# Shared feed-forward steps of 512 columns in a fused attention and mixture-of-experts layer

### What is the reference?

```python
x = x + _layernorm(attn(_layernorm(x)))          # chunks of 128 tokens, 16 heads of 16, gated group norm, @ Wo
h = _layernorm(x)                                # T = 4096 rows
top_logits, top_indices = jax.lax.top_k(h @ router_w, 2)
scores = softmax(top_logits)
# each row goes through its two experts: (silu(g) * u) @ w2[e], with g, u = split(row @ w1[e]), INTER = 512
shared = silu(h @ w_gate) * (h @ w_up) @ w_down  # w_gate, w_up: 256 x 1024, w_down: 1024 x 256
x = x + _layernorm(combined + shared)
```

### Which lines change?

It joins two pieces of 128 columns into one step of 512: a bank now holds the gate products of two column blocks, or the up products, in place of a gate and an up product. Silu, multiplication, rounding and low part then each take 128x512 elements, four times a unit instead of eight times 128x256. The gate bank is free after the silu, the up bank after the multiplication. In the last unit the down products of both row tiles collect in two other banks, a quarter of the inner columns at a time; its second row tile is evicted into a buffer of its own. GpSimd's wait for all shared stores stands after the gather of the sixth tile, not ahead of the gather of the fourth. The places at which every engine does its pieces, and much of the work between them, are put in another order; of that only examples are shown. The squares of the group norm now go into the buffer oT, with one more wait.

```diff
-        sg = fb("sg", [P, 2, 2 * C])
+        sg = fb("sg", [P, 2, 4 * C])
...
+        def is_last(unit):
+            return isinstance(unit, int) and unit == UNITS - 1
...
-                sp.dma_start(shared_d[bass.ds(unit * 2 * C + i * C, C), :], ysh[:, :]).then_inc(shared_out, 16)
+                sp.dma_start(shared_d[bass.ds(unit * 2 * C + i * C, C), :], (y if is_last(unit) and i == 1 else ysh)[:, :]).then_inc(shared_out, 16)
...
             def piece(unit, parity, p):
                 if p == "split":
                     return
-                n = unit * PIECES + p
-                bank = FB[p % 2]
-                if not (isinstance(n, int) and n < 2):
-                    pe.wait_ge(piece_free, n - 1)
+                if p >= 8 and is_last(unit):
+                    for q in range(4 if p == 8 else 0):
+                        pe.wait_ge(act_lo, unit * 4 + q + 1)
+                        for i in range(2):
+                            tok = slice(i * C, (i + 1) * C)
+                            last = product((A2, A3)[i][:, 0:D], [([aT[:, a, j, tok] for a in range(2)], [wDn[:, a, j, :] for a in range(2)])
+                                                                 for j in (2 * q, 2 * q + 1)], q == 0, q == 3)
+                            if q == 3:
+                                last.then_inc(piece_ready, 1)
+                    return
+                bank, used = FB[p % 2], unit * 5 + p // 2
+                if not (isinstance(used, int) and used < 1):
+                    pe.wait_ge(piece_free[p % 2], used)
...
                     for half in range(2):
-                        cols = slice(half * SHARED + p * P, half * SHARED + (p + 1) * P)
+                        first_col = p % 2 * SHARED + (p // 2 * 2 + half) * P
+                        cols = slice(first_col, first_col + P)
...
-                    nc.scalar.activation(sg[:, p % 2, :], FB[p % 2][:, 0:2 * C], ACT.Silu, scale=s(C_F)).then_inc(piece_act, 1)
+                    nc.scalar.activation(sg[:, p // 2 % 2, :], FB0[:, :], ACT.Silu, scale=s(C_F)).then_inc(piece_free[0], 1)
                 else:
-                    act.wait_ge(shared_out, (unit * 2 + p - 7) * 16)
-                    nc.scalar.activation(ysh[:, :], FB[p % 2][:, 0:D], ACT.Copy, scale=s(C_FD), accum_out=y_mean).then_inc(piece_free, 1)
-                    act.wait_ge(piece_free, unit * PIECES + p + 1)
-                    nc.scalar.activation(ysh[:, :], ysh[:, :], ACT.Identity, scale=-float(D), bias=y_mean).then_inc(y_centred, 1)
+                    bank = (A2, A3)[p - 8] if is_last(unit) else FB[p % 2]
+                    dst, mean = (y, last_mean) if is_last(unit) and p == 9 else (ysh, y_mean)
+                    if dst is ysh:
+                        act.wait_ge(shared_out, (unit * 2 + p - 7) * 16)
+                    nc.scalar.activation(dst[:, :], bank[:, 0:D], ACT.Copy, scale=s(C_FD), accum_out=mean).then_inc(piece_free[p % 2], 1)
+                    act.wait_ge(piece_free[p % 2], unit * 5 + 5)
+                    nc.scalar.activation(dst[:, :], dst[:, :], ACT.Identity, scale=-float(D), bias=mean).then_inc(y_centred, 1)
...
             def piece(unit, p):
-                if p != "split" and p < 8:
-                    dve.wait_ge(piece_act, unit * 8 + p + 1)
-                    nc.vector.scalar_tensor_tensor(sg[:, p % 2, :], FB[p % 2][:, 2 * C:], s(C_FU), sg[:, p % 2, :],
-                                                   ALU.mult, ALU.mult).then_inc(piece_free, 1)
+                if p in (1, 3, 5, 7):
+                    q = p // 2
+                    dve.wait_ge(piece_ready, unit * PIECES + p + 1)
+                    dve.wait_ge(piece_free[0], unit * 5 + q + 1)
+                    nc.vector.scalar_tensor_tensor(sg[:, q % 2, :], FB1[:, :], s(C_FU), sg[:, q % 2, :],
+                                                   ALU.mult, ALU.mult).then_inc(piece_free[1], 1)
...
+                odd(0)
+                even(0)
                 if "attend" in on and c == 2:
                     pe.wait_ge(decayed, 4 * t)
                     pe.wait_ge(stage_sum, 3 * b + 3)
...
-                even(0)
-                odd(0)
                 even(1)
...
-            pool.wait_ge(shared_out, 16 * CHUNKS + 16)
-            pool.wait_ge(tables_ready, 3)
-
             def tile_slot(j, i, m):
                 if has(j, 3):
                     gather(j + 3, i + 3, m)
                 if has(j, -3):
                     k = (i - 3) % 4
+                    if isinstance(j, int) and j == 3:
+                        pool.wait_ge(shared_out, 16 * CHUNKS + 16)
+                        pool.wait_ge(tables_ready, 3)
```

### What does the profiler show before the change?

How to read it: one execution, slowest core, us unless ns; L and a number is a source line. 1 busy time by engine, 2 the same in 40 slices (tenths; PEclk the granted TensorE clock), 3 DMA queues, 4 the chain that set the end, 5 groups by cost and what they waited for, 6 DMA issues and landing times.

```text
span 996.4 us, 27786 instructions
## 1 busy us (share of the span) xinstructions
PE 891.0 (89%) x7892; PEld 634.9 (64%) x7893; DVE 691.2 (69%) x1907; ACT 577.7 (58%) x1282; POOL 570.4 (57%) x548
## 2 busy tenths in 40 slices
PE   3676999999999999999999977799999999999960
PEld 1344767777777867777777756466666666666640
DVE  4678889798889888888888976154545555555536
ACT  3755767767667767667677653254444444445434
POOL 2344656767767676676567563245555555555534
PEclk9777999999999999999999999899999999999995
DMA  9111222313223222222222210354343434334339
GB/s 315 47 38 60 75 70 81 97 49 97 79 64 90 85 56 86 69 74 79 58 86 90 64 45 23 106 139 81 53 64 53 60 56 58 59 53 64 58 35 336
DMA packets 84532, 80.97 MB, mean 81 GB/s; under 512 B 29168, under 2 KB 77440, under 8 KB 84320
## 3 DMA queue, kind: packets, MB, share of 16 engines
q1 hardware_dynamic: 68768, 61.56, 20.8%
q0 software_dynamic: 15712, 18.76, 11.6%
HBM read 54.06 MB, written 27.30 MB: 82 GB/s over the span
## 4 chain that ended last, share of the span: by engine, by line
PE 68%; DVE 16%; issue 6%; DMA 5%; ACT 3%; POOL 1%; DVEq 0%; SPq 0%; POOLq 0%; ACTq 0%
PE bank L541 53%; PE bank L844 3%; DMA shared_d<-res,sidx 3%; PE bank L664 3%; DVE sd L1281 2%; PE bank L656 2%; PE bank L639 2%; DVE aT L1187 1%; PE bank L603 1%; DVE w1s L1274 1%; DVE sg L1196 1%; ACT eg L1106 1%; PE bank L707 1%; PE bank L769 1%; DVE st L1463 1%
## 5 line engine op out<-in xcount | busy, mean ns | idle before, releaser
L541 PE MATMUL bank<-w1s,eT 128*128 x852 | 197.7, 382 | 6.9 <-DVE eT L1529 6.9
L541 PE MATMUL bank<-rT,wF 128*128 128x256 f16 x1536 | 186.3, 274 | 2.1 <-DVE sg L1196 1.8
L1707 POOL DMA_INDIRECT shared_d<-res,sidx x71 | 112.9, 1590 | 123.1 <-DMA shared_d<-res,sidx 68.2
L541 PEld LDWEIGHTS bank<-rT,wF 128*128 128x128 f16 x1536 | 144.8, 98 | 27.3 <-DVE sg L1196 5.8
L541 PEld LDWEIGHTS bank<-w1s,eT 128*128 128x128 f16 x852 | 83.8, 98 | 94.4 <-issue 10.3
L1548 DVE SCALAR_TENSOR_TENSOR eg<-bank,exp_scale,eg 128x512 f32<-128x512 f32 x71 | 53.3, 751 | 122.3 <-PE bank L541 115.4
L541 PE MATMUL bank<-w2s,eaT 128*128 x852 | 104.7, 273 | 0.7 <-issue 0.7
L541 PE MATMUL bank<-wA,xT 128*128 128x512 f16 x384 | 99.6, 399 | 4.9 <-DVE wA L1172 4.9
L1281 DVE SCALAR_TENSOR_TENSOR sd<-bank,sc,c 128x512 f32<-128x512 f32 x128 | 91.3, 745 | 17.9 <-PE bank L639 17.6
L541 PE MATMUL bank<-wF,aT 128*128 128x256 f16 x768 | 92.9, 280 | 7.4 <-DVE aT L1187 6.4
L1626 POOL TENSOR_TENSOR rcs<-qk,c 128x1024 f32<-128x1024 f32 x32 | 76.1, 2377 | 40.9 <-ACT qk L1006 40.8
(11 more groups left out here) (204 smaller groups left out, 1725.4 us busy)
## 6 DMA issues: line engine op xcount, KB each, us to landing
stage<-in_L_ffn_w SPq DMA_DIRECT2D x48, 512.0 KB, 3.5
xin<-in_L_attn_x SPq DMA_DIRECT2D x32, 128.0 KB, 2.8
res_d<-x SPq DMA_DIRECT2D x32, 128.0 KB, 2.1
rows_d<-rows SPq DMA_DIRECT2D x32, 128.0 KB, 1.8
shared_d<-ysh SPq DMA_DIRECT2D x32, 128.0 KB, 1.8
cx<-res_d SPq DMA_DIRECT2D x8, 512.0 KB, 4.2
cs<-shared_d SPq DMA_DIRECT2D x8, 512.0 KB, 6.4
out<-cs SPq DMA_DIRECT2D x8, 512.0 KB, 5.3
```

Source lines behind the costliest of these rows:

```text
L541: last = nc.tensor.matmul(bank, left, right, start=i == 0, stop=i == len(steps) - 1)
L1707: nc.gpsimd.indirect_dma_start(out=shared_d[:, :], in_=res[k][:, :], in_offset=None, out_offset=bass.IndirectOffsetOnAxis(ap=sidx[k][:, 0: ...
```

### How long did it take before?

| what | value |
| --- | --- |
| time, median of 3 runs | 996.06 us (995.14 to 996.59) |
| the profiled execution's own time | 998.37 us |
| its span | 996.4 us |
| TensorE (PE) busy | 891.0 us, 89% |
| VectorE (DVE) busy | 691.2 us, 69% |
| ScalarE (ACT) busy | 577.7 us, 58% |
| GpSimd (POOL) busy | 570.4 us, 57% |
| mean granted TensorE clock | 0.958 |

### What was expected?

TensorE was taken to bound the steady slots, busy 96.84 of 100 us. Gaps 2 us, the last unit's chain wait 3 and the store's wait 4 summed to 9 us, giving 987 us, between 976 and 997, faster with 0.78.

### Did it help?

Run time went down by 0.87%.

The changed kernel takes 986.13 us (median of 4 runs, 984.59 to 986.87) where the kernel before took 996.33 us beside it; the ratio is 0.9913, with a 95% interval of 0.9885 to 0.9941. On another chip, in six runs, the changed kernel took 984.75 us against 997.07 us, ratio 0.9878 (0.9859 to 0.9897). It is faster by some 10 to 12 us.

The account below looks back on a forecast made before the run.

Parts of the forecast that it names:

- The sum of 9 us: Whole kernel: 2 us of TensorE's small gaps, 3 us of the last unit's chain wait, 4 us of the store's wait.
- The store's wait: End of the pipeline: the second row tile waits 3.90 us for the first one's store; its own buffer wins 4 us.
- The down products by quarters: Last unit: three quarters of the down products can start under its chain, winning the chain's wait, about 3 us.
- The steady slots: Steady slots: TensorE is the limit, about 3 us in 100 idle; 2 us won, VectorE's relief mostly off the critical path.
- small gaps: TensorE in the steady slots: 2 us of its small gaps counted as won, a guess, since reordered streams may open new ones.
- GpSimd's moved wait: End of the pipeline, GpSimd: its moved wait was counted as nothing.
- The other side: Steady slots: new order makes TensorE wait for in-order ScalarE or VectorE, 13 us against 7, giving 1002 us; slower 0.13.

### Why was the prediction right, and where its sum was not?

The prediction gave 987 us, from 976 to 997, faster; 986.1 us was measured. The main cause of the gain is the end of the pipeline, and there the store that held ScalarE. With the end put back, and all else of the change kept, the kernel took 990.11 us beside 984.75 on the same chip, 5.4 us of the 12.3 by which the change was faster there; with nothing but the buffer added to the kernel before, it went from 996.08 to 991.02 us. By the profiles the rest is about 3 us of the start and 3 us of the steady slots. One set of times does not fit: with the wait for the store alone put back into the changed kernel, six runs had a median of 985.4 us, no more than the 986.1 us with whole down products on the same chip, though the end was 3.2 us longer in its profile. Why is open. The sum of 9 us came near by terms that erred both ways, and that they cancelled was in part luck.

- **The store's wait: 4 us forecast, 5 to 6 found.** The forecast took the store's 3.90 us as its price. In ScalarE's program the silu of the first expert tile stands behind the second row tile, so the wait held it too, until 636.06 us. TensorE then stood idle for 5.08 us, the granted clock fell to 0.50, and the second tile's 12 matmuls took 4.96 us. With the buffer alone added to the kernel before, the wait was 1.17 us and the 12 matmuls took 2.77. The stall costs itself, 3.9 us, and the slow stretch behind it, 2.2 us: the stretch from the first matmul of the last shared unit to that of the fourth expert tile went from 43.2 to 37.1 us. The size hangs on the store, though: in one execution of the changed kernel with its end put back the store took 1.86 us, and that stretch was 40.0 us.
- **The down products by quarters: 3 us forecast, 0.1 found.** They did run under the chain, and ended 5.6 us earlier, counted from the first matmul of the last unit (17.0 against 22.6 us). With whole down products put back into the changed kernel the same stretch took 36.8 us instead of 36.7. The step that failed was to follow only the matmuls: the first gathered tile comes only about 3 us behind their new end, and TensorE waited 2.97 us for it and ran the tile behind that wait at 1.2 GHz, 4.78 us for 12 matmuls. The tile started 2.1 us earlier and took 2.0 us longer; the gain was spent on a wait that had been hidden until then. Adding this term to the store's failed too, for the two overlap: where the second row tile went through the shared buffer, the quarters were worth 3.0 us (39.9 against 42.9), and with a buffer of its own 0.1.
- **The steady slots: 2 us forecast, 3.0 found, for another reason.** The forecast called the wider steps' relief mostly off the critical path and counted on small gaps. With the steps split in two again, in the new order, four slots took 69.61 us, as before, instead of 69.20, and the kernel 990.2 us, where the changed kernel with whole down products, whose steps are wide, took 986.1 on the same chip. So with narrow steps the new order gained nothing there. In that kernel TensorE, 97% busy, waited 1.9 us in 300 us for VectorE's last low part ahead of the down products' matmuls; with wide steps that wait is not there. The kernel before did not have it either. It waited longer for the routed rows instead, 0.6 us in a loop of four slots against 0.2 with narrow steps in the new order and 0.3 in the changed kernel. So the new order moved TensorE's waits, and the wide steps took away the one that it would have opened. TensorE's waits in the profile account for only part of the gain over the kernel before; the rest is open. Whether wide steps would win as much in the old order was not tried. The Trainium skill, "Perfetto Trace Analysis", section "Optimizing Scalar/DVE Operations", says that grouping into larger operations can help if the engine is saturated. The traces agree that one larger operation takes less time than two (746 ns for 512 columns, 2 x 479 for 256), but VectorE was busy only 86 of 100 us: here the larger ones helped because TensorE waited for one of their results when they were split.
- **The start: nothing forecast, about 3 us found.** Two conversions of the shared weights on VectorE, 3.46 us, had stood between the residual and the row statistics; the change's new order takes them off that chain. With three of them put back, the first shared unit started at 88.1 us, against 84.8 in the changed kernel and 87.9 before. The move is part of the new order, and the prediction never looked at the chain of the first slots. The start varies by about 2 us by itself: with the same instructions up to the last unit, six kernels in the new order started their first unit at 83.4 to 85.8 us, and two in the old order at 87.9 and 86.9. In the times the three conversions show less: 987.3 us, 1.3 above the run with whole down products on the same chip, with overlapping intervals.
- **GpSimd's moved wait: nothing forecast.** It was not tried alone. (By the code it now stands behind the gather of the seventh tile, not of the sixth.) The fourth gather moved from 638.2 to 620.6 us, but with the wait put back together with the rest of the end its tile still followed the third at 4.6 us, as in the changed kernel.
- **The other side.** The rival, that the new order makes TensorE wait 0.4 us more in every slot and the kernel ends at 1002 us, did not come: the loop of four slots became 0.41 us shorter.

### What carries over to other kernels?

Where two stages meet, look for a wait of an in-order engine that stands ahead of the next stage's first work: its price is the wait and what the next stage's engine loses until it is fed, not the wait alone. Before moving work earlier, ask what else the next step needs; the quarters ended 5.6 us earlier and won 0.1. Two terms at the same place can overlap, so try them together and apart before adding them. And a part that seems fully bound by one engine can still have one result in each round for which that engine waits; the step that makes it is worth shortening, even if its own engine has time to spare.

### What did the runs show of the hardware?

Waits of TensorE of 2.6 to 5.1 us at the hand-over between the stages were followed by stretches at a granted clock of 0.50 to 0.60, in which the 12 matmuls of an expert tile took 4.1 to 5.0 us instead of 2.77. Tiles with no such wait ahead of them, only one of 0.7 to 1.2 us, took the 2.77, as with the buffer alone at a granted clock of 1.00. The store of 128 KB that held ScalarE took 3.90 to 3.94 us in three profiled executions and 1.86 us in a fourth; in five where nothing waited for it, it landed in 1.7 to 2.0 us. So the worth of taking it off the chain can't be read from one profile.
